# Four graph layers on one core: products padded to 128 contracted rows, and a written step order for each engine

**Profiler page.** How to read it: one execution, slowest core, us unless ns; L and a number is a source line. 1 busy time by engine, 2 the same in 40 slices (tenths; PEclk the granted TensorE clock), 3 DMA queues, 4 the chain that set the end, 5 groups by cost and what they waited for, 6 DMA issues and landing times.

```text
span 2118.7 us, 40124 instructions
## 1 busy us (share of the span) xinstructions
PE 1825.2 (86%) x15328; PEld 1326.5 (63%) x15328; DVE 1565.1 (74%) x3719; ACT 1166.3 (55%) x2531; POOL 313.1 (15%) x415
## 2 busy tenths in 40 slices
PE   2678899898989989898998989899898989899864
PEld 2456575766757576675757667575766667576633
DVE  4346778787877878787777878777777877777763
ACT  0545557384655748465574846466484646648312
POOL 1101020211212021121202021120202112020001
PEclk7889999999999999999999999999999999999986
DMA  2303020211313021130301113030211203121000
GB/s 85 77 30 81 31 80 12 69 52 31 90 31 83 19 60 51 33 88 31 87 25 50 51 42 80 31 90 22 60 41 50 71 31 90 31 57 35 1 11 10
DMA packets 67583, 106.05 MB, mean 50 GB/s; under 512 B 17857, under 2 KB 28225, under 8 KB 67393
## 3 DMA queue, kind: packets, MB, share of 16 engines
q1 hardware_dynamic: 56896, 78.30, 13.6%
q0 software_dynamic: 10496, 25.18, 4.1%
HBM read 27.92 MB, written 8.39 MB: 17 GB/s over the span
## 4 chain that ended last, share of the span: by engine, by line
PE 65%; DVE 21%; ACT 7%; issue 3%; POOL 1%; SPq 1%; DMA 0%; DVEq 0%; ACTq 0%
PE A_ring L519 12%; PE A_ring L649 11%; PE A_ring L629 7%; PE B_bank L785 6%; PE A_ring L714 5%; PE B_pair L714 5%; PE A_sums L667 5%; PE B_pair L519 5%; DVE B_probsT L1172 4%; DVE probs L1044 3%; PE B_pair L768 2%; DVE A_xn L995 2%; DVE qk_lo L1034 2%; DVE B_xn L995 2%; PE A_ring L683 1%
## 5 line engine op out<-in xcount | busy, mean ns | idle before, releaser
L1044 DVE CUSTOM_DVE_ANT_0 probs<-A_ring,mask 128x512 f32<-128x512 f32 x576 | 389.1, 687 | 140.6 <-PE A_ring L629 126.9
L852 ACT ACTIVATE probs<-probs,neg_max 128x512 f32<-128x512 f32 x576 | 416.2, 723 | 64.1 <-DVE neg_max L1044 64.1
L859 ACT ACTIVATE A_probsT<-A_ring 128x512 f32<-128x512 f32 x576 | 342.8, 598 | 93.1 <-PE A_ring L649 87.0
L649 PE MATMUL A_ring<-ident,probs 128*128 128x128 f32 x2304 | 355.7, 278 | 21.9 <-DVE neg_max L1044 14.9
L1172 DVE SCALAR_TENSOR_TENSOR B_probsT<-r_all,gf,adjT 128x512 f32<-128x512 f32 x512 | 362.4, 741 | 9.6 <-ACT r_all L899 8.8
L649 PEld LDWEIGHTS A_ring<-ident,probs 128*128 128x128 f32 x2304 | 263.5, 141 | 140.4 <-issue 65.6
L629 PE MATMUL A_ring<-k_stack,q_stack 128*128 128x512 f32 x512 | 242.7, 484 | 23.3 <-ACT A_val L847 11.7
L488 POOL TENSOR_SCALAR adjT<-adjT 128x2048 bf16<-128x2048 bf16 x16 | 30.4, 1897 | 951.2 <-DVE B_probsT L1172 951.2
L629 PEld LDWEIGHTS A_ring<-k_stack,q_stack 128*128 128x128 f32 x512 | 95.4, 189 | 103.9 <-issue 92.9
L785 PE MATMUL B_bank<-B_probsT,B_val 128*32 128x512 f32 x1024 | 136.5, 605 | 25.0 <-DVE B_probsT L1172 25.0
L667 PE MATMUL A_sums<-A_probsT,A_val 128*32 128x128 f32 x4096 | 138.8, 276 | 0.2
(11 more groups left out here) (198 smaller groups left out, 3672.6 us busy)
## 6 DMA issues: line engine op xcount, KB each, us to landing
adj_in<-in_adj SPq DMA_DIRECT2D x32, 512.0 KB, 4.3
q_stack<-qk_hi SPq DMA_DIRECT2D x256, 64.0 KB, 2.5
k_stack<-qk_hi SPq DMA_DIRECT2D x256, 64.0 KB, 2.0
x_in<-in_x SPq DMA_DIRECT2D x16, 512.0 KB, 4.0
q_stack<-qk_lo POOLq DMA_DIRECT2D x128, 64.0 KB, 2.3
k_stack<-qk_lo POOLq DMA_DIRECT2D x128, 64.0 KB, 2.4
q_stack<-qk_lo SPq DMA_DIRECT2D x128, 64.0 KB, 2.0
k_stack<-qk_lo SPq DMA_DIRECT2D x128, 64.0 KB, 2.0
```

The costliest lines, as they stand in the source:

```text
L649: mm = pe.transpose(bank[:, m * P:(m + 1) * P], probs[:, k % RING, m * P:(m + 1) * P], ident[:, :])
L852: act.activation(probs[:, k % RING, :], probs[:, k % RING, :], ACT.Exp, scale=-1.0, bias=neg_max[:, k:k + 1], accum_out=den[:, k:k + 1]).t ...
L859: act.activation(A.probsT[:, slot, :], bank, ACT.Copy).then_inc(kept.sem, 1)
L1044: dve.tensor_tensor_reduce(out=probs[:, k % RING, :], in0=bank, in1=mask[s][:, t, :], scale=1.0, scalar=3e38, op0=ALU.add, op1=ALU.min, ac ...
```

**Old kernel.**

- median time: 2118.92 us
- profiled execution's own time: 2120.47 us
- span of that execution: 2118.7 us
- TensorE (PE) busy: 1825.2 us, 86%
- PE weight loads (PEld, beside PE): 1326.5 us, 63%
- VectorE (DVE) busy: 1565.1 us, 74%
- ScalarE (ACT) busy: 1166.3 us, 55%
- GpSimd (POOL) busy: 313.1 us, 15%
- chain that ended last: PE 65%, DVE 21%, ACT 7%, issue 3%

**Reference program.**

```python
h = jnp.maximum(_layernorm(x, axis=-1), 0.0)
x = x + _L0_gnn_ref(h, adj, Wq, Wk, Wv, Wo)      # 8 heads of 32, masked softmax(q k / sqrt(32)) v, relu, @ Wo
h = jnp.maximum(_layernorm(x, axis=-1), 0.0)
x = x + _L1_gnn_ref(h, adj, W, b, attn)          # h' = h W^T + b; elu(softmax(mask(h' attn h'^T)) h')
h = jnp.maximum(_layernorm(x, axis=-1), 0.0)
x = x + _L2_gnn_ref(h, adj, W, a)                # 8 heads: softmax(mask(leaky(s_i + s_j))) (h W), elu
h = jnp.maximum(_layernorm(x, axis=-1), 0.0)
x = x + _L3_gnn_ref(h, W, a, adj)                # one head, leaky(s_i + s_j), softmax over axis 1, leaky
```

**Change tried.** Three arrays get 128 partitions, the added ones zero: `pick` and `r_split` (64 before) and `rgf` (96 before). So B.spread contracts 128 rows, and B.factors transposes 128 columns instead of 96. `TURNS`, `merged`, `steps_a` and `steps_b` go; `ORDER` names every step of every engine. Around the end of layer 0 the order of VectorE was, written out from `TURNS`: A.score0.31, A.den0.1, B.weights2.21 to 23, A.halve0.1, B.weights2.24 to 28, A.wo.0, B.weights2.29 to 31, A.stats.1, A.norm.1, B.out2.1, A.turn_norm.1, B.elu2.0, A.h1.0. TensorE had B.out2.0 between A.score0.30 and A.turn.27, and A.wo.0, B.pv2.12 to 15, B.out2.1, A.turn_norm.1, A.h1.0 at the end. GpSimd had B.elu2.0, A.stats.1, A.edges_next.0, B.stats.1, A.edges_next.1, A.stats_next.0.

```diff
-TURNS = {
-    "PE": [7, 1, 4, 1, 3, 2, 3, 2, 3, 1, 4, 1, 5, 1, 3, 1, 6, 1, 3, 1, 8, 3, 1, 1, 1, 1, 1, 1, 5, 1, 3, 1, 8,
-           1, 5, 1, 4, 3, 1, 5, 9, 1, 2, 1, 1, 1, 3, 2, 1, 3],
-    "DVE": [0, 1, 3, 1, 3, 1, 2, 1, 1, 1, 3, 1, 1, 1, 1, 2, 2, 1, 1, 2, 1, 1, 1, 1, 1, 1, 1, 2, 2, 1, 1, 1, 1,
-            2, 3, 2, 2, 1, 3, 1, 2, 2, 2, 3, 1, 5, 1, 3, 2, 1, 1, 1, 1, 1, 5, 1, 3, 1, 1, 5, 2, 9, 2, 3],
...
+ORDER = {
+    "PE": """
...
+        A.score0.19 B.spread.4 A.turn.16 A.score0.20 B.pv2.2 A.turn.17 A.score0.21 A.turn.18 B.pv2.3 A.out0.0
+        A.pv0.3 A.score0.22 A.turn.19 A.score0.23 A.turn.20 B.spread.5 A.score0.24 A.turn.21 A.score0.25 B.pv2.4
+        B.pv2.5 A.pv0.4 B.pv2.6 A.turn.22 A.score0.26 A.turn.23 B.spread.6 A.score0.27 A.turn.24 A.score0.28
+        B.spread.7 A.turn.25 A.score0.29 A.turn.26 B.pv2.7 A.score0.30 A.turn.27 A.score0.31 A.pv0.5 A.pv0.6 B.pv2.8
+        B.pv2.9 A.turn.28 A.turn.29 A.turn.30 A.turn.31 A.out0.1 A.pv0.7 B.pv2.10 B.pv2.11 A.wo.0 B.out2.0 B.pv2.12
+        B.pv2.13 B.pv2.14 B.pv2.15 A.turn_norm.1 B.out2.1 A.h1.0 A.proj1.0 A.proj1.1 A.score1.0 A.score1.1
+        A.score1.2 B.turn_norm.1 A.turn.32 A.score1.3 B.v3.0 A.turn.33 A.turn_norm_next.0 B.sums3.0 A.turn.34
+        A.qk_next.0 A.qk_next.1 A.turn.35 B.masks_next.0 B.masks_next.1 A.pv1.0 B.masks_next.2 B.masks_next.3
+        B.pv3.0
+    """,
+    "DVE": """
...
+        A.score0.22 A.score0.23 B.weights2.14 B.weights2.15 A.score0.24 A.halve0.0 A.score0.25 A.score0.26
+        A.score0.27 A.score0.28 A.score0.29 B.weights2.16 B.weights2.17 B.weights2.18 B.weights2.19 B.weights2.20
+        A.score0.30 A.score0.31 B.weights2.21 B.weights2.22 A.den0.1 B.weights2.23 B.weights2.24 B.weights2.25
+        B.weights2.26 B.weights2.27 A.halve0.1 B.weights2.28 B.weights2.29 B.weights2.30 B.weights2.31 A.wo.0
+        A.stats.1 B.out2.0 A.norm.1 A.turn_norm.1 B.out2.1 B.elu2.0 A.h1.0 B.stats.1 A.proj1.0 A.proj1.1 B.norm.1
+        A.score1.0 A.stats_next.0 A.score1.1 A.score1.2 B.turn_norm.1 A.norm_next.0 A.score1.3 B.edge_sums3.0
...
+    "POOL": """
+        B.stats.0 A.qk.2 A.qk.3 B.elu2.0 A.stats.1 B.stats.1 A.edges_next.0 A.edges_next.1 A.stats_next.0
+        A.qk_next.0 A.qk_next.1 B.store.0
+    """,
...
-        pick = sb("pick", [2 * DK, H, P], F32R)
+        pick = sb("pick", [P, H, P], F32R)
...
-        rgf = sb("rgf", [3 * DK, N])
-        r_split = sb("r_split", [2 * DK, N], F32R)
+        rgf = sb("rgf", [P, N])
+        r_split = sb("r_split", [P, N], F32R)
...
-                    mm = pe.transpose(B.bank[1][:, t * 3 * DK:(t + 1) * 3 * DK], rgf[:, t * P:(t + 1) * P],
-                                      ident[0:3 * DK, 0:3 * DK])
+                    mm = pe.transpose(B.bank[1][:, t * P:(t + 1) * P], rgf[:, t * P:(t + 1) * P], ident[:, :])
...
+            zeros = pick_f[2 * DK:P, 0:NT, :].rearrange("p h m -> p (h m)")
+            link(dve.tensor_copy(r_split[2 * DK:P, :], zeros))
+            link(dve.tensor_copy(rgf[3 * DK:P, :], zeros[DK:2 * DK, :]))
```

More of the change, by code:

```diff
@@ L80 @@
 BEFORE_IT = {use: RING_USES[n - 3] if n >= 3 else ("", 0) for n, use in enumerate(RING_USES)}
-TURNS = {
-    "PE": [7, 1, 4, 1, 3, 2, 3, 2, 3, 1, 4, 1, 5, 1, 3, 1, 6, 1, 3, 1, 8, 3, 1, 1, 1, 1, 1, 1, 5, 1, 3, 1, 8,
-           1, 5, 1, 4, 3, 1, 5, 9, 1, 2, 1, 1, 1, 3, 2, 1, 3],
-    "DVE": [0, 1, 3, 1, 3, 1, 2, 1, 1, 1, 3, 1, 1, 1, 1, 2, 2, 1, 1, 2, 1, 1, 1, 1, 1, 1, 1, 2, 2, 1, 1, 1, 1,
-            2, 3, 2, 2, 1, 3, 1, 2, 2, 2, 3, 1, 5, 1, 3, 2, 1, 1, 1, 1, 1, 5, 1, 3, 1, 1, 5, 2, 9, 2, 3],
-    "ACT": [5, 1, 7, 1, 3, 2, 5, 1, 1, 1, 24, 2, 1, 1, 3, 1, 6, 1, 16, 1, 1, 1, 5, 1, 4, 1, 1, 4, 3, 4, 1, 1],
-    "POOL": [0, 1, 2, 1, 2, 1, 4, 1],
-    "SP": [5],
-}
@@ L94, in merged @@
[L94 to L205, removed]
@@ new lines @@
+ORDER = {
+    "PE": """
+        A.v.0 A.score0.0 A.score0.1 A.qk.2 A.qk.3 A.score0.2 A.score0.3 A.turn.0 A.score0.4 A.turn.1 A.score0.5
+        B.turn_norm.0 A.turn.2 A.score0.6 A.turn.3 A.score0.7 B.sums2.0 A.turn.4 A.score0.8 B.v2.0 B.factors.0
+        A.turn.5 A.score0.9 A.turn.6 A.pv0.0 B.spread.0 A.score0.10 A.turn.7 B.spread.1 A.score0.11 A.turn.8
+        B.spread.2 A.score0.12 A.turn.9 A.pv0.1 A.score0.13 A.turn.10 A.score0.14 B.spread.3 A.turn.11 A.score0.15
+        A.turn.12 A.score0.16 A.pv0.2 B.pv2.0 B.pv2.1 A.turn.13 A.score0.17 A.turn.14 A.score0.18 A.turn.15
+        A.score0.19 B.spread.4 A.turn.16 A.score0.20 B.pv2.2 A.turn.17 A.score0.21 A.turn.18 B.pv2.3 A.out0.0
[9 more added lines that the diff above has]
+    "DVE": """
+        B.stats.0 A.score0.0 A.score0.1 A.qk.2 A.score0.2 A.qk.3 A.score0.3 B.norm.0 A.score0.4 A.score0.5
+        B.turn_norm.0 A.score0.6 B.sums2.0 A.score0.7 A.score0.8 B.factors.0 A.score0.9 A.score0.10 A.score0.11
+        A.score0.12 B.weights2.0 B.weights2.1 A.score0.13 A.score0.14 B.weights2.2 A.score0.15 B.weights2.3
+        B.weights2.4 A.score0.16 A.den0.0 B.weights2.5 B.weights2.6 A.score0.17 A.score0.18 B.weights2.7 A.score0.19
+        A.score0.20 B.weights2.8 B.weights2.9 B.weights2.10 A.score0.21 B.weights2.11 B.weights2.12 B.weights2.13
+        A.score0.22 A.score0.23 B.weights2.14 B.weights2.15 A.score0.24 A.halve0.0 A.score0.25 A.score0.26
[4 more added lines that the diff above has]
+        A.score1.0 A.stats_next.0 A.score1.1 A.score1.2 B.turn_norm.1 A.norm_next.0 A.score1.3 B.edge_sums3.0
+        A.turn_norm_next.0 B.edge_sums3.1 B.edge_sums3.2 B.edge_sums3.3 B.edges3.0 A.qk_next.0 A.qk_next.1
+        B.edges3.1 B.edges3.2 B.edges3.3 B.masks_next.0 B.values3.0 B.values3.1 B.values3.2 B.values3.3
+        B.masks_next.1 A.pv1.0 A.elu1.0 B.masks_next.2 B.masks_next.3 B.store.0
+    """,
+    "ACT": """
+        A.v.0 A.exp.0 A.qk.2 A.qk.3 A.exp.1 A.exp.2 A.turn.0 A.exp.3 A.turn.1 B.turn_norm.0 A.turn.2 A.exp.4
+        A.turn.3 A.exp.5 A.turn.4 A.exp.6 A.exp.7 B.factors.0 A.turn.5 A.exp.8 A.turn.6 A.exp.9 B.spread.0 A.turn.7
+        B.spread.1 A.turn.8 A.exp.10 A.turn.9 A.exp.11 B.spread.2 A.turn.10 A.exp.12 A.turn.11 B.spread.3 A.exp.13
+        A.exp.14 A.exp.15 A.turn.12 A.exp.16 A.turn.13 A.turn.14 A.turn.15 A.exp.17 A.turn.16 A.exp.18 A.turn.17
+        A.exp.19 A.turn.18 A.exp.20 A.out0.0 A.exp.21 A.turn.19 A.turn.20 A.exp.22 B.spread.4 B.spread.5 A.turn.21
+        A.halve0.0 A.exp.23 A.exp.24 A.exp.25 A.turn.22 A.turn.23 A.exp.26 A.turn.24 B.spread.6 A.exp.27 A.turn.25
+        A.turn.26 B.spread.7 A.exp.28 A.turn.27 B.copy2.0 A.exp.29 A.exp.30 A.exp.31 A.turn.28 A.turn.29 A.turn.30
+        A.turn.31 A.out0.1 A.halve0.1 B.copy2.1 A.turn_norm.1 B.elu2.0 A.proj1.0 A.proj1.1 A.exp.32 B.turn_norm.1
+        A.exp.33 A.exp.34 A.turn.32 A.exp.35 B.v3.0 A.turn_norm_next.0 A.turn.33 B.edge_sums3.0 A.turn.34
+        B.edge_sums3.1 B.edge_sums3.2 A.qk_next.0 B.edge_sums3.3 A.qk_next.1 A.turn.35 B.edges3.0 B.edges3.1
+        B.edges3.2 B.edges3.3 A.elu1.0 B.store.0
+    """,
+    "POOL": """
+        B.stats.0 A.qk.2 A.qk.3 B.elu2.0 A.stats.1 B.stats.1 A.edges_next.0 A.edges_next.1 A.stats_next.0
+        A.qk_next.0 A.qk_next.1 B.store.0
+    """,
+    "SP": """
+        A.qk.2 A.qk.3 A.load_next.0 A.qk_next.0 A.qk_next.1
+    """,
+}
@@ L208, in build, with steps_of @@
+def steps_of(engine):
+    for word in ORDER[engine].split():
+        stream, name, k = word.split(".")
+        yield stream, name, int(k)
 def build(nc, x, adj, Wq, Wk, Wv, Wo, W1, b1, attn, W2, a2, W3, a3, out):
@@ L386, in build @@
         attn_t = probs[:, 0, :].rearrange("p (c d) -> p c d", c=C)
-        pick_f = raw2[0:2 * DK, 3072:3072 + H * P].rearrange("p (h m) -> p h m", h=H)
+        pick_f = raw2[:, 3072:3072 + H * P].rearrange("p (h m) -> p h m", h=H)
         n_raw = len(MATRICES)
         def batches(engine, steps):
-            both = merged(engine, steps)
+            both = list(steps_of(engine))
+            ahead_of = lambda stream, name: (stream == "A") + name.endswith("_next")
             def run(order, b):
                 for stream, name, k in order:
-                    ahead = (stream == "A") + name.endswith("_next")
+                    ahead = ahead_of(stream, name)
                     steps[stream, name](b - 1 + ahead, (b - 1 + ahead) % 2, k)
[L399 to L404, removed]
+            run([step for step in both if ahead_of(*step[:2]) == 2], -1)
+            run([step for step in both if step[0] == "A"], 0)
+            run([step for step in both if step[0] == "B" and ahead_of(*step[:2])], 0)
             for b in range(1, BATCH - 1):
                 run(both, b)
-            run([step for step in both if step[0] == "B" or not step[1].endswith("_next")], BATCH - 1)
-            run(only("B", False), BATCH)
+            run([step for step in both if ahead_of(*step[:2]) < 2], BATCH - 1)
+            run([step for step in both if not ahead_of(*step[:2])], BATCH)
         def stack_quarters(engine, j, quarters, signals):
@@ L888, in factors @@
                 act.wait_ge(cbias_ok.sem, cbias_ok.at(b, 1))
```

(4 more changed lines are left out.)

**Forecast.** TensorE was taken as saturated in the softmax stretch, with VectorE's chain setting the gap behind it. Terms 2.0 + 0.5 + 1.0 + 0.6 - 0.4 = 3.7 us a batch, 56 us over 15 batches, gave 2063 us, range 2020 to 2102.

**After the run.** The edit saved 5.4% of the run time.

The changed kernel takes 2005.3 us (median of 4 runs, 2004.65 to 2008.6) beside 2119.0 us for the kernel before: a ratio of 0.9464, 95% interval [0.9448, 0.948]. First the page of after: its span, busy times, the granted clock in 40 slices, the chain by engine, and one group.

The account below looks back on a forecast made before the run.

Parts of the forecast that it names:

- the gap of TensorE behind the layer-0 stretch: Behind the long softmax stretch: TensorE busy 3.07 of 6 us, length set by VectorE's chain; shortening it moves the end.
- the padded rows change no time: 64-row products padded to 128: no time change, since 64 rows already take 479 ns for 512 columns.
- in the saturated stretch only taking products out helps: Long softmax stretch of a batch: TensorE busy 6.00 of 6 us, so only removing products there shortens it.
- three steps of B.weights2 and 2.0 us off VectorE's chain: Between second lower half and moments: three weights2 steps (1.99 us) move to where TensorE is late, counted 2.0 us a batch.
- The bound that was set on it: Limit on the VectorE chain's gain: TensorE's Wo product needs about 3 us, so 2.0 us and no more.
- the sum: Gains and loss per batch: 2.0 + 0.5 + 1.0 + 0.6 - 0.4 = 3.7 us, 56 us over 15 overlapped batches.
- The A_xn term: Four A_xn operations, 2.16 us beside GpSimd's mask conversion against 406 ns each alone: about 0.5 us a batch back.
- 0.6 us a batch: Clock behind the gap: a shorter, fuller gap may stop its fall, worth 1.7 us, of which 0.6 was counted.
- The 1.0 us for B.out2.0: Eight transposes of B.out2.0 leave the saturated stretch for the gap: 1.0 us a batch gained.
- The loss of 0.4 us a batch for delayed maskings: Deduction of 0.4 us a batch: second adjacency half arrives later, and longer weights2 runs delay some score maskings.
- starve the three-bank ring: Rival: five weights2 between two maskings idle TensorE 1.7 us more than won per batch, 2145 us; slower by over 0.2%: 0.09.

**Why the prediction was wrong.**

The forecast said faster, and it was; it named the gap of TensorE behind the layer-0 stretch as the source. But it counted 56 us, and the kernel gained 113.7 us, 2119.0 to 2005.3 us. The gain has two main causes of like size. VectorE's chain in the gap is shorter: 38.6 us, measured by putting the longer chain back into the new kernel with the clock kept up. And TensorE changes less often between products of different array forms: 17.5 us by the padding and 22.3 us by the grouping of narrow products, measured in two runs, which the forecast put at nothing. The A_xn operations (about 11 us) and the clock add to them.

**The main cause of the miss: changes of the array's form.** The step that failed is "the padded rows change no time", with its premise that in the saturated stretch only taking products out helps. The forecast held the padded rows to be without effect, because a product over 64 rows takes 479 ns for 512 columns, as long as one over 128. It read the duration and not the distance to the neighbours. A product over 64 rows, or one of 32 columns, among products over the full 128x128 array makes TensorE later at its borders: a score product of 512 columns starts a following transpose after 0.32 to 0.34 us, a 64-row product after 0.43 us, and the same product padded to 128 rows, in the same order, after 0.28 us. A 128-column transpose starts its like after 109 ns and a 32-column product after 202 ns. Padding alone took the kernel before from 2121.2 to 2103.8 us. The new order also puts the 32-column products side by side: 10 runs of them a batch in place of 17. With only that undone the new kernel takes 2027.6 us in place of 2005.3. Together that is about 40 us of the 113.7 us (17.5 + 22.3), nearly all of it in the stretch that the forecast called saturated and without idle time to give. It was: the time came out of its busy time. The Trainium skill, TensorEngine Tiling (Array Packing), section Key Properties under Tiling Modes, says: "Mode switching requires drain". The traces agree in kind: behind a 64-row product the next one starts after 0.43 us, behind the padded one after 0.32 us, and both runs confirm that it reaches the time of the kernel. They show the distances and not what TensorE does in them.

**The largest single source was forecast, and mis-sized.** The forecast took three steps of B.weights2 and 2.0 us off VectorE's chain, which runs from the second lower half of the attention result (A.halve0.1) to the moments (A.stats.1), and 0.5 us off the four A_xn operations. The distance from A.pv0.7's end to the last A_xn fell by 3.26 us a batch. The forecast counted one step too few: of eight steps behind the lower half (five and then three) four are left, so four moved ahead of it. They can run there because TensorE's B.pv2.8 and B.pv2.9, which free the buffers that these steps write, are listed ahead of the last four score transposes. The chain takes 3.95 us now instead of 6.5 us, 2.55 us less. The bound that was set on it is near: TensorE's Wo product takes 3.05 us in the new kernel, and the second half of the residual starts right behind it. With the eight steps put back behind the lower half, five and three, the new kernel took 2053.7 us; with filler products in the gap besides, so that the clock stayed up, 2043.9 us. So the chain is worth 38.6 us, against 30 us in the sum. The A_xn term is about 0.75 us a batch (2.16 to 1.39 us in one), or 11 us over 15 batches, where 0.5 us was counted. In the 14 batches of the old kernel in which GpSimd's mask conversion runs beside them, one of the four takes 1.13 to 1.23 us; in the two batches without it, and in the whole new kernel, each takes 0.41 us.

**The clock: right in kind, and counted too low.** The forecast gave it 0.6 us a batch. In the kernel before, the granted clock is at its lower level, 1.2 GHz, once in 14 of the 15 overlapped batches, as a rule for 3.4 us and just as the W1T products (A.h1.0) start, after a gap in which TensorE is busy 3.07 of 6 us. After the change it is busy there for 5.06 of 6 us, and the clock stays at 2.4 GHz from 171 to 1888 us. Filler transposes in the gap of the old kernel, with nothing else changed, took it from 2121.2 to 2098.5 us; a batch became 1.3 us shorter. The Trainium skill, TensorE: Matmul & The Clock Gate, Part 1: The HAM clock gate, says that the throttled state is the default and that activity releases it; this run agrees, since added work that nobody uses raised the clock and shortened the kernel. About 1.0 us a batch of this was given back, a loss that the forecast did not have: the stretch from the first W1T product to the first score of layer 1 takes 8.71 us, and 7.69 us in the old order with filler. TensorE waits there for A_val, 14.1 us in all, which it did not before. VectorE's B.elu2.0 stood ahead of A.h1.0 in both orders; what moved is B.out2.1, from ahead of A.turn_norm.1 to behind it, and its 0.9 us now stand between the W1T products' operand and A_val. This was read from the traces and not tried.

**The 1.0 us for B.out2.0: it was not net.** The forecast counted 1.0 us because this step leaves the saturated stretch. Its eight transposes left the saturated stretch (0.87 us from their first start to the next product's), but B.pv2.9 (0.86 us) came in, so nothing is left.

**The loss of 0.4 us a batch for delayed maskings: not seen.** The forecast took it off because longer runs of B.weights2 would delay some score maskings. Between the first Wv product and A.pv0.7 TensorE idled 2.78 us before and 2.71 us after. Five B.weights2 in a row did not starve the three-bank ring of score blocks.

The stretches of a batch add up: 3.26 us in the gap (2.53 us the chain, 0.73 us A_xn), 2.81 us in the layer-0 stretch, 0.28 us of the clock after what was given back, and 0.68 us between the first score of layer 1 and A.pv1, makes 7.03 us; the batch fell by 7.01 us. In the layer-0 stretch the two runs with one thing put back give 1.26 us for the 64-row products and 1.48 us for the parted 32-column products, 2.74 of the 2.81 us. The 0.68 us were not isolated; in the traces TensorE's waits for B_xn, 0.8 us in each overlapped batch before, are gone. Over 15 overlapped batches 7.01 us is 105 us; the other 8.5 us lie in the first and last batches and were not looked at further.

**What to carry to other kernels.**

A matmul's duration does not tell its cost: measure the distance from its start to its neighbours' starts, and compare it with the same neighbours without it. Where TensorE is busy all the time, put products of one array form side by side, and pad a lone product over 64 rows to 128 if its columns stay the same. Behind a gap, look for a fall of the granted clock: useful work moved into the gap, or even unused transposes, can pay by the clock alone. Count the steps between two events in both lists before pricing a move.

**What the runs showed of the hardware.**

- A 512-column product over 64 rows has the duration of one over 128 rows (0.49 and 0.48 us), but holds the next product back by 0.1 us more. Padding eight of them a batch saved 17.5 us in the old order and 17.9 us in the new.
- The 96-row transposes paid no such border: they started 116 ns after a 256-column product before, and the 128-row ones 114 ns after; among themselves they were 82 ns apart, and with 128 columns 109 ns.
- Twenty-four unused transposes a batch made a kernel 22.7 us faster: only the stretch in which the clock had fallen became shorter, 7.69 us in place of 8.99.
- What a fall of the clock costs depends on where it lands. In the kernel before, 14 falls of mostly 3.4 us began as the W1T products started, and keeping them away gained 22.7 us. With the longer chain back in the new kernel the clock fell for 3.4 us in 11 batches, but 1.5 to 3.7 us ahead of the W1T products, partly in TensorE's idle time, and keeping it up gained only about 10 us of the 48.4.
- Beside GpSimd's conversion of a mask of 128x1024 elements (1.04 us or more), one VectorE operation on 128x256 elements took 1.13 to 1.23 us in place of 0.41, in each of 14 batches, and ended just after the conversion did.
